# First attention of a five-stage kernel: one maximum and one exponential placed earlier in each head, and another order of the first loads

## What was changed

VectorE takes the maximum of the first set (512 columns) before K's low part instead of after it. ScalarE takes the exponential of that set before the high copy of Q instead of after it. The other two sets stay where they were. At the start, x and the context of the first batch are loaded before the weights and made ready first; the weights come in the order V, Q, K instead of Q, K, V; TensorE turns x and context and projects V once W_V is there, and waits for the rest behind that.

```diff
         @block.sync
-            for n, w in enumerate((W_Q, W_K, W_V)):
+            sp.dma_start(rows_of(X, 0, 0, TT)..., x[0]...).then_inc(x_ld[0], 16)
+            sp.dma_start(ctx_in[:, :]..., ctx[0]...).then_inc(ctx_ld, 16)
+            for n, w in enumerate((W_V, W_Q, W_K)):
...
         @block.vector
+            statistics(0)
+            for stage_of_ctx in stages_of_batch[:stages_of_batch.index(statistics)]:
+                stage_of_ctx(0)
+            normalise(0)
+            x_low(0)
+            x_wide(0)
+
+            dve.wait_ge(xn_ready, 1)
+            dve.wait_ge(ctxb_ready, 1)
             setup = Steps(dve, sem("setup"))
-            for n, w in enumerate((wq, wk, wv)):
+            for n, w in enumerate((wv, wq, wk)):
...
-            for stage_of_batch in stages_of_batch:
-                if stage_of_batch:
-                    stage_of_batch(0)
...
-            def row_max(n):
+            def row_max(n, sets):
...
-                for k, blocks in enumerate(SETS):
+                for k, blocks in tuple(enumerate(SETS))[sets]:
...
             for n, i, h in steps(-LEAD):
                 if is_head(n - 1):
                     take_turned(n - 1)
+                if is_head(n + 1):
+                    row_max(n + 1, slice(0, 1))
                 if is_head(n + LEAD - 1) and n > -LEAD:
                     k_part(n + LEAD - 1)
                 if is_head(n + 1):
-                    row_max(n + 1)
+                    row_max(n + 1, slice(1, ALL_SETS))
                 if is_head(n + LEAD):
                     q_part(n + LEAD)
...
         @block.scalar
-            for n in range(3):
-                act.wait_ge(stage_ld[n % 2], 32 * (n // 2 + 1))
...
+            size(0)
             copy_x(0)
             copy_ctx(0)
+            size(1)
             for u in range(8):
                 take_v(0, u)
+            size(2)
+            double(1)
+            double(2)
+            act.wait_ge(wts_ld, 16 * 8)
+            act.wait_ge(tables_ready, 3)
+            act.preload_act_table_set("natural_log_exp_and_others")
             for n, i, h in steps(-LEAD):
                 if is_head(n + LEAD - 1) and n > -LEAD:
                     k_part(n + LEAD - 1)
                 if is_head(n - 1):
                     take_turned(n - 1)
+                if is_head(n + 1):
+                    exponent(n + 1, slice(0, 1))
                 if is_head(n + LEAD):
                     q_part(n + LEAD)
                 if is_head(n + 1):
-                    exponent(n + 1)
+                    exponent(n + 1, slice(1, ALL_SETS))
...
         @block.tensor
-            pe.wait_ge(wts_ready, 3)
-            pe.wait_ge(doubled, 2)
-            pe.wait_ge(tables_ready, 3)
-            pe.wait_ge(wts_ld, 16 * 8)
...
             turn_x(0)
             turn_ctx(0)
             pe.wait_ge(ctxT_ready, 1)
+            pe.wait_ge(wts_ready, 1)
             for u in range(8):
...
                 project_v(0, u)
+            pe.wait_ge(doubled, 2)
+            pe.wait_ge(tables_ready, 3)
+            pe.wait_ge(wts_ld, 16 * 8)
```

More of the change, by code:

```diff
@@ L294, in _ @@
         def _(sp):
-            for n, w in enumerate((W_Q, W_K, W_V)):
+            sp.dma_start(rows_of(X, 0, 0, TT).rearrange("p (t d) -> p t d", t=TT),
+                         x[0].rearrange("(t p) d -> p t d", p=P)).then_inc(x_ld[0], 16)
+            sp.dma_start(ctx_in[:, :].rearrange("p (t d) -> p t d", t=TT),
+                         ctx[0].rearrange("(t p) d -> p t d", p=P)).then_inc(ctx_ld, 16)
+            for n, w in enumerate((W_V, W_Q, W_K)):
                 if n >= 2:
@@ L300, in _ @@
                                  w[:, c * P:(c + 1) * P, :].rearrange("h p d -> p h d")).then_inc(stage_ld[n % 2], 16)
[L301 to L309, removed]
+            for i in range(1, B):
+                sp.dma_start(rows_of(X, i, 0, TT).rearrange("p (t d) -> p t d", t=TT),
+                             x[i].rearrange("(t p) d -> p t d", p=P)).then_inc(x_ld[i], 16)
+                sp.wait_ge(ctxb_ready, i)
                 sp.dma_start(ctx_in[:, :].rearrange("p (t d) -> p t d", t=TT),
@@ L365, in _ @@
         def _(dve):
-            setup = Steps(dve, sem("setup"))
-            for n, w in enumerate((wq, wk, wv)):
[L368 to L385, removed]
             step = Steps(dve, dve_steps)
@@ L441, in _ @@
                                normalise, x_low, x_wide)
-            for stage_of_batch in stages_of_batch:
-                if stage_of_batch:
-                    stage_of_batch(0)
-            def row_max(n):
+            statistics(0)
[6 more added lines that the diff above has]
+            dve.wait_ge(ctxb_ready, 1)
+            setup = Steps(dve, sem("setup"))
+            for n, w in enumerate((wv, wq, wk)):
+                dve.wait_ge(stage_ld[n % 2], 32 * (n // 2 + 1))
+                src = [a for a in (stages[n % 2], t8[:, :], h8[:, :], mag, big[:, :], m16[:, :])]
+                if n:
+                    src = [a.rearrange("p (c h d) -> p (c h) d", c=DC, h=H) for a in src]
+                    dst = w[:, :, :, 0, :].rearrange("p c h d -> p (c h) d")
+                else:
+                    dst = w[:, :, :].rearrange("p c n -> p (c n)")
+                fp8_parts(dve, setup, *src[:3])
+                dve.wait_ge(size_ready, n + 1)
+                fp8_join(dve, setup, dst, *src[1:])
+                setup.wait()
+                if n == 1:
+                    setup(dve.tensor_scalar(dst, dst, DH0 ** -0.5, None, ALU.mult))
+                    setup.wait()
+                dve.sem_inc(wts_ready, 1)
+            dve.wait_ge(wts_ld, 16 * 8)
+            dve.tensor_scalar(bq[:, :], bq[:, :], DH0 ** -0.5, None, ALU.mult).then_inc(tables_ready, 1)
+            def row_max(n, sets):
                 if n >= 2:
                     dve.wait_ge(exp_ready, TT * (n - 1))
-                for k, blocks in enumerate(SETS):
+                for k, blocks in tuple(enumerate(SETS))[sets]:
                     dve.wait_ge(rows_psum, ALL_SETS * n + k + 1)
@@ L565, in take_v, with exponent @@
                                ).then_inc(v_taken, 1)
-            def exponent(n):
+            def exponent(n, sets):
                 if n >= 2:
                     act.wait_ge(turned_2, n - 1)
-                for k, blocks in enumerate(SETS):
+                for k, blocks in tuple(enumerate(SETS))[sets]:
                     act.wait_ge(max_ready, ALL_SETS * n + k + 1)
@@ L607, in take_z, with size, double @@
                                bias=bv[:, p % NPAIR:p % NPAIR + 1]).then_inc(z_ready, 1)
+            def size(n):
+                act.wait_ge(stage_ld[n % 2], 32 * (n // 2 + 1))
+                if n:
+                    act.wait_ge(wts_ready, n)
+                act.activation(mag, stages[n % 2], ACT.Abs).then_inc(size_ready, 1)
+            def double(n):
+                act.wait_ge(wts_ready, n + 1)
+                w = (wq, wk)[n - 1]
+                act.activation(w[:, :, :, 1, :].rearrange("p c h d -> p (c h) d"),
+                               w[:, :, :, 0, :].rearrange("p c h d -> p (c h) d"), ACT.Copy).then_inc(doubled, 1)
+            size(0)
             copy_x(0)
             copy_ctx(0)
+            size(1)
             for u in range(8):
                 take_v(0, u)
+            size(2)
[4 more added lines that the diff above has]
+            act.preload_act_table_set("natural_log_exp_and_others")
             for n, i, h in steps(-LEAD):
```

## The computation

```python
def _L0_xattn_ref(query_input, key_input, value_input, W_Q, W_K, W_V, W_O, b_Q, b_K, b_V, b_O):
    q = jnp.einsum('bpm,hmd->bphd', fp8_round(query_input), fp8_round(W_Q)) + b_Q
    k = jnp.einsum('bpm,hmd->bphd', fp8_round(key_input), fp8_round(W_K)) + b_K
    v = jnp.einsum('bpm,hmd->bphd', fp8_round(value_input), fp8_round(W_V)) + b_V
    scores = jnp.einsum('bqhd,bkhd->bhqk', q, k) / attn_scale
    scores = jnp.where(causal[None, None], scores, jnp.float32(IGNORE))
    pattern = jax.nn.softmax(scores, axis=-1)
    z = jnp.einsum('bkhd,bhqk->bqhd', v, pattern)
    return jnp.einsum('bqhd,hdm->bqm', z, W_O) + b_O
...
x = x + _L0_xattn_ref(_layernorm(x, axis=-1), ctx_1024, ctx_1024, ...)
```

## Where the time went without the edit

| what | value |
|---|---|
| time, median of 3 runs | 2805.38 us (2804.68 to 2805.89) |
| the profiled execution | 2808.24 us, its span 2806.5 us |
| first Q projection of the first attention starts | 62.27 us |
| 100 to 300 us: TensorE / VectorE / ScalarE / GpSimd busy | 184.91 / 159.14 / 151.04 / 99.56 of 200 us |
| granted TensorE clock, 100 to 905 us | 1.00 |

### Its profile

How to read it: one execution, slowest core, us unless ns; L and a number is a source line. 1 busy time by engine, 2 the same in 40 slices (tenths; PEclk the granted TensorE clock), 3 DMA queues, 4 the chain that set the end, 5 groups by cost and what they waited for, 6 DMA issues and landing times. The chain is left out here.

```text
span 2806.5 us, 46401 instructions
## 1 busy us (share of the span) xinstructions
PE 2377.4 (85%) x15767; PEld 1591.2 (57%) x15845; DVE 1937.4 (69%) x3658; ACT 1582.9 (56%) x2855; POOL 922.8 (33%) x1004
## 2 busy tenths in 40 slices
PE   1899999999999576499999957689999659999998
PEld 0676776776776353233333323355555548888886
DVE  5877877877876585488888736577777266666664
ACT  2777777777776232177777701156666344544543
POOL 2445445445444111101111111012333324454453
PEclk9999999999999777789999968889999869999999
DMA  4000000000000683333333112232221244454542
GB/s 100 16 1 16 16 1 16 16 1 9 1 2 1 165 245 123 125 112 115 91 101 110 34 43 71 86 88 66 75 70 57 76 122 145 148 143 149 152 137 59
DMA packets 178451, 217.78 MB, mean 78 GB/s; under 512 B 45343, under 2 KB 123424, under 8 KB 178240
## 3 DMA queue, kind: packets, MB, share of 16 engines
q1 hardware_dynamic: 162560, 181.16, 21.0%
q0 software_dynamic: 15680, 33.88, 4.9%
HBM read 156.16 MB, written 64.55 MB: 79 GB/s over the span
## 5 line engine op out<-in xcount | busy, mean ns | idle before, releaser
L349 POOL TENSOR_SCALAR l_row_probs<-l_row_probs,l_sums_inv 128x384 f32<-128x384 f32 (+2 forms) x384 | 374.1, 989 | 442.7 <-DVE l_sums_inv L471 442.7
L1080 DVE TENSOR_REDUCE l_maxes<-l_ps 128x2 fp32r<-128x1024 f32 x256 | 311.3, 1221 | 65.6 <-PE l_ps L958 62.4
L1133 ACT ACTIVATE l_probs<-l_ps 128x1024 f32<-128x1024 f32 x256 | 258.1, 1022 | 92.1 <-PE l_ps L997 91.7
L575 ACT ACTIVATE l_row_probs<-l_ps,l_minus_max 128x512 f32<-128x512 f32 (+3 forms) x512 | 262.3, 531 | 0.9 <-DVE l_minus_max L454 0.9
L1080 DVE TENSOR_REDUCE sa_maxes<-sa_ps 128x2 fp32r<-128x1024 f32 (+3 forms) x256 | 203.9, 820 | 80.4 <-PE sa_ps L966 80.3
L694 PE MATMUL l_ps<-l_K,l_Q 128*128 128x256 f32 (+2 forms) x1024 | 253.4, 367 | 0.1
L454 DVE TENSOR_REDUCE l_minus_max<-l_ps 128x1 f32<-128x512 f32 (+3 forms) x512 | 213.4, 473 | 0.5 <-PE l_ps L696 0.5
L1133 ACT ACTIVATE sa_probs<-sa_ps 128x1024 f32<-128x1024 f32 (+1 forms) x192 | 165.8, 879 | 82.7 <-PE sa_ps L1006 82.7
L694 PEld LDWEIGHTS l_ps<-l_K,l_Q 128*128 128x128 f32 x1024 | 164.6, 191 | 24.8 <-issue 0.3
L710 PE MATMUL l_ps<-ident,l_row_probs 128*128 128x128 f32 x1280 | 164.3, 275 | 1.7 <-POOL l_row_probs L349 1.5
L2533 ACT ACTIVATE X<-ex_ps 128x512 f32<-128x512 f32 x114 | 68.3, 599 | 165.5 <-PE ex_ps L2475 165.4
(11 more groups left out here) (368 smaller groups left out, 5806.9 us busy)
## 6 DMA issues: line engine op xcount, KB each, us to landing
ex_raw<-in_L_ffn_w_dram SPq DMA_DIRECT2D x171, 256.0 KB, 3.6
l_QS<-l_q SPq DMA_DIRECT2D x192, 64.0 KB, 2.2
l_KS<-l_k SPq DMA_DIRECT2D x192, 64.0 KB, 2.2
sa_QS<-sa_q SPq DMA_DIRECT2D x192, 64.0 KB, 2.2
l_v<-kv_V SPq DMA_DIRECT2D x8, 1024.0 KB, 4.3
l_V<-l_v SPq DMA_DIRECT2D x32, 256.0 KB, 2.6
sa_KS<-sa_k SPq DMA_DIRECT2D x192, 32.0 KB, 1.9
X<-in_x_dram SPq DMA_DIRECT2D x8, 512.0 KB, 5.0
```

The lines of the kernel that those rows point to most:

```text
L349: pool.tensor_scalar(part, part, sums_inv[:, n % 2, qt:qt + 1], None, ALU.mult).then_inc(scaled, 1)
L575: act.activation(row_probs[:, n % 2, to:to + w], ps[:, at:at + w], ACT.Exp, bias=minus_max[:, n % 2, qt:qt + 1], accum_out=sums[:, n % 2, ...
L1080: dve.tensor_reduce(self.maxes[:, n % 3, slot:slot + HALF + 1:HALF], ps[:, to:to + 2 * BANK].rearrange("p (e m) -> p e m", e=2)[:, :, off: ...
L1133: act.activation(self.probs[:, n % 4, :, to:to + w], ps[:, at:at + 2 * BANK].rearrange("p (e m) -> p e m", e=2)[:, :, 0:w], ACT.Exp, scale ...
```

## Expected

The prediction took TensorE to set the first attention's pace, after a serial VectorE start. Start -12.5 us and loop +30 us made net +18 us: 2822 us, range 2798 to 2845.

## Measured

The edit hardly moved the run time (+0.47%).

The changed kernel takes 2818.96 us (median of 5 runs, 2818.44 to 2822.71), against 2805.89 us before (5 runs, 2804.68 to 2808.72). The ratio is 1.0047, with a 95% interval of 1.0032 to 1.0061: about 13 us slower. The profiled execution's span is 2816.5 us, against 2806.5.

A forecast was written before the change was run, and what follows sets the result against it.

The forecast's parts named there:

- the start's gain: Before the first Q projection: with x and context first, that projection comes about 12.5 us sooner, -12.5 us.
- the loop's loss: Over 128 heads of the first attention: 0.25 to 0.4 us each, less some overlap, +30 us with a wide margin.
- let all of the gain count: At the start: nothing is in front of the first Q projection, so all 12.5 us count.
- A stall of about 0.4 us where VectorE is on time: Loop: the early maximum ends near 509.1, K's low part near 509.85, and TensorE stalls about 0.4 us.
- nothing takes it back later: Loop, after the 0.4 us stall: nothing later recovers it, since TensorE doesn't wait for exponentials.
- heads where VectorE is late already: Loop, 45 waits, 33.7 us: the maximum adds to the wait, less what ScalarE's earlier exponential frees, about 0.25 us.
- less some overlap: Loop total: an unsized deduction from 128 heads at 0.25 to 0.4 us, giving +30 us.
- its case for the other side: Loop: backlogged heads gain from filling VectorE's idle 0.6 us, so the loop loses nothing: 2793 us; faster had chance 0.22.

## Looking back

### Why the prediction was right, and what in it was off

**The main cause.** TensorE projects K, scores a head, and then projects the next Q into the same bank of its output memory, PSUM, from which K's low part is still being read. Before the change K's low part was, in most heads, done about when the scores were, so TensorE hardly waited. The maximum of 512 columns ahead of it (0.69 us) made it 0.44 us later in a typical head, and TensorE, which sets the pace of this loop, paid: its waits for K's low part went from 33.7 us in 45 heads to 65.8 us in 118. From the first Q projection to the last ("the loop" below) it took 848.6 us instead of 825.2. The new start gave back 10.7 us, and the kernel ended 13 us slower, 2818.96 against 2805.89 us.

**Shown by taking parts away.** With the new start and the old order in the loop the kernel took 2796.8 us; with the old start and the new order 2830.5 us. With everything of the change but the early maximum it took 2792.7 us. With the maxima of two sets ahead of K's low part instead of one, 2884.1 us, and 126 of the 127 heads were longer again, by 0.49 us on average.

**The forecast: 2822 us, range 2798 to 2845, 0.69 for slower.** The direction was right, and the total was 3 us off. That it came so close is in part luck: the start's gain was put 1.8 us too high and the loop's loss 6.6 us too high, and the two errors have opposite effects on the total.

**The start, forecast as 12.5 us sooner.** The mechanism was right, the size 1.8 us too high: 10.7 us. The prediction let VectorE start the weights at about 20.5 us. W_V, requested behind x and context, landed at 22.0 us. Then the first weight took VectorE 9.9 us from 22.1, where the next took 9.2 with one more operation in it (a scaling of 0.69 us); GpSimd's addition of the bias to x ran beside the first. The prediction also let all of the gain count. With the new start alone the first three heads took 1.2 us longer than before, at a granted clock of 0.50 (1.2 GHz, the lower of two levels) instead of 0.95 in the first of them: TensorE now stands idle for over 12 us in front of the first Q projection.

**A stall of about 0.4 us where VectorE is on time.** Right: in the head at 507 us TensorE's next load of weights came 0.45 us later. That nothing takes it back later is right too, as the table by heads below shows.

**The loop, forecast as +30 us over 128 heads.** The loop lost 23.4 us. The two halves of the change, apart and together, all with the new start:

| loop, us | exponential behind Q's copy | exponential ahead |
|---|---|---|
| maximum behind K's low part | 826.4 | 821.9 |
| maximum ahead | 875.8 | 848.6 |

The early maximum alone costs 49.4 us. The early exponential gives back 27.2 us of that, over half. The traces show in which heads. A head is here the time from one load of Q's weights to the next, and the 127 are sorted by how long TensorE waited for K's low part in the kernel with the new start alone. The last two columns are us gained or lost (+ is longer) against that kernel:

| TensorE's wait for K's low part | heads | only the maximum ahead | both ahead (the change) |
|---|---|---|---|
| under 0.35 us | 80 | +35.2 | +33.1 |
| 0.35 to 0.6 us | 15 | +8.1 | -0.5 |
| over 0.6 us | 32 | +6.1 | -10.4 |

The first line is as forecast: 0.41 us a head with the whole change, and the early exponential gives almost nothing back there. The term that was off is the one for heads where VectorE is late already. The prediction let the maximum add to their wait, less what the earlier exponential frees, and counted 0.25 us for each. At its prices the two kinds of heads come to about 44 us (80 at 0.4, 47 at 0.25), which "less some overlap" made 30. But the 47 heads of the last two lines lost nothing: they became 11 us shorter together, 10.4 us of it in 32 heads, and the sum against the new start alone is 22.2 us. Those 32 behaved as the prediction had described in its case for the other side (its 0.22 for faster), in which VectorE fills idle time in front of K's low part. But they were too few, and with the maximum alone they did not gain. One of them, by the loads of Q's weights at its start and end, in the kernel with the new start alone, in the one with the maximum ahead as well, and in the kernel after:

```profile
480.96 0.13 PEld L671 LDWEIGHTS l_ps<-l_xnT,l_wq 128*128 128x128 bf16 x2 [0.15 <-issue]
486.30 0.13 PEld L671 LDWEIGHTS l_ps<-l_xnT,l_wq 128*128 128x128 bf16 x2 [0.90 <-ACT l_K L580]
...
506.42 0.13 PEld L673 LDWEIGHTS l_ps<-l_xnT,l_wq 128*128 128x128 bf16 x2 [0.56 <-issue]
511.81 0.13 PEld L673 LDWEIGHTS l_ps<-l_xnT,l_wq 128*128 128x128 bf16 x2 [1.07 <-ACT l_K L582]
...
490.14 0.13 PEld L675 LDWEIGHTS l_ps<-l_xnT,l_wq 128*128 128x128 bf16 x2 [0.56 <-issue]
495.03 0.13 PEld L675 LDWEIGHTS l_ps<-l_xnT,l_wq 128*128 128x128 bf16 x2 [0.55 <-issue]
```

The head takes 5.34, 5.39 and 4.89 us. In the first of these kernels VectorE stood idle for 0.45 us in front of K's low part, until ScalarE had made K's high part. TensorE indeed doesn't wait for exponentials, but VectorE does, for the sums that it inverts, and its next maximum and K's low part stand behind that. With the maximum ahead and the exponential late, ScalarE waited 120.5 us for the Q projection and VectorE 56.1 us for the sums. With the exponential early too, ScalarE waited 39.6 us, and the trace shows no wait of VectorE for the sums. Where VectorE is on time it waits for the first scores anyway (83 times in the kernel after from 100 to 900 us, 71 with the exponential late); where it is late, K's low part comes sooner.

Of the 27.2 us, 18.0 are a shorter wait for K's low part. Another 8.3 lie in five heads of the line from 0.35 to 0.6 us: with the exponential late, the granted clock fell there (0.81 over such a head) and TensorE's matmuls took longer. Why it fell in those five heads and not in others like them stays open.

**The stages behind the first attention** show no part in it. From the last matmul of the output projection to the end of the span it is 1891.3 us before and 1887.2 us after, and 1886 to 1892 us in all the kernels that were run.

### What to carry to other kernels

When an operation is moved ahead of another on a busy engine, look first at who waits for the one that is pushed back, and at how much slack it had in a typical step: here it was about 0.1 us in the head at 507 us, and a 0.69 us operation in front of it cost 0.41 us in each of 80 heads. Filling an engine's idle time costs where what follows the idle time is what the pacing engine waits for; it gained, 10.4 us in 32 heads, only where that result was late already and the work in front of it had come earlier too. Sort the steps by that before pricing them all alike. Two moves in one change can have opposite signs: here the new order of loads was worth keeping, the maximum was not, and the exponential without it gave 4 us, which is at the edge of the spread of the runs.

### What was not expected of the hardware

In the new start VectorE and GpSimd overlap, and instructions of both take longer than they did before. VectorE's halving of the context took 2.38 us instead of 0.69, while GpSimd cleared a buffer of 2048 columns (2.28 us instead of 1.87). GpSimd's power for the variances took 2.33 us instead of 1.05, and its four additions of the bias 5.71 us instead of 2.77. Over the first weight, VectorE's two 2048-column conversions by 0.5 and by 2 took 1.74 us each instead of 1.22. The same instructions for the next weight, with GpSimd idle, took 1.22 us again. Not every overlap slowed both: beside GpSimd's power VectorE's own instructions kept the lengths that they had before.

The Trainium skill, page "SBUF — State Buffer", section "Who interferes with whom", says that VectorE and GpSimd share a port pair, and that a conversion or tensor_scalar in VectorE's two-port modes contends with GpSimd, so that the one which issues second waits. The trace agrees in that both engines had longer instructions where they overlapped; which of them held the port at what time it doesn't show, and no run here moved GpSimd's work away to test it. While context was made ready it cost little, since VectorE then still waited 0.67 us for W_V. Over the first weight it lay on the path, and the longer instructions there add up to about 1.4 us.
